# Cross-attention and a mixture of experts: score bursts over four row groups, merges by three and two, and products of the identity ahead of the first transposes

**Profile.** One profiled execution on the slowest core, in us unless ns is written; L12 is line 12 of the kernel. 1 busy time (PEld: TensorE's weight loads), 2 busy tenths in 40 slices (PEclk: granted clock), 3 DMA queues, 4 the chain that ended last, 5 costly groups with the idle time before them and its releaser, 6 DMA issues.

```text
span 182.1 us, 3778 instructions
## 1 busy us (share of the span) xinstructions
PE 167.4 (92%) x1481; PEld 134.9 (74%) x1481; DVE 105.7 (58%) x224; ACT 80.7 (44%) x163; POOL 54.1 (30%) x93
## 2 busy tenths in 40 slices
PE   0699999998899999999999999799999999999972
PEld 0466777686778877777878788588888888888862
DVE  3777675765523665546544874568385549444453
ACT  2362264553045455666676456165346422222230
POOL 4265000531322564545756702435000000000000
PEclk9999999999759999999999999999999999999998
DMA  6999910000000000000000000750000188000003
GB/s 157 281 223 289 260 24 2 5 1 4 0 7 0 0 7 0 5 0 5 2 4 0 0 4 23 258 185 4 2 0 0 30 257 296 1 0 0 4 0 115
DMA packets 13041, 11.18 MB, mean 61 GB/s; under 512 B 6456, under 2 KB 10448, under 8 KB 13024
## 3 DMA queue, kind: packets, MB, share of 16 engines
q1 hardware_dynamic: 9584, 7.14, 14.3%
q0 software_dynamic: 544, 2.10, 4.2%
q10 hardware_dynamic: 2896, 1.70, 3.7%
HBM read 9.79 MB, written 1.08 MB: 60 GB/s over the span
## 4 chain that ended last, share of the span: by engine, by line
PE 87%; DVE 5%; issue 2%; DMA 2%; ACT 1%; POOL 1%; DVEq 0%; ACTq 0%
PE bank L803 38%; PE bank L1095 11%; PE bank L916 10%; PE bank L923 8%; PE bank L1032 4%; PE bank L901 4%; PE bank L981 2%; DMA x_sb<-in_x 2%; PE bank L849 2%; PE bank L832 2%; PE bank L884 1%; PE bank L992 1%; PE bank L1013 1%; PE bank L946 1%; DVE x_sb L655 1%
## 5 line engine op out<-in xcount | busy, mean ns | idle before, releaser
L293 POOL TENSOR_SCALAR_AFFINE_SELECT probsT<-probsT 128x512 f32<-128x512 f32 x32 | 19.8, 638 | 40.8 <-ACT probsT L391 40.8
L594 DVE TENSOR_REDUCE m_sb<-bank 128x4 f32<-128x512 f32 x32 | 20.6, 685 | 17.8 <-PE bank L916 17.8
L391 ACT ACTIVATE probsT<-bank 128x512 f32<-128x512 f32 x32 | 17.9, 590 | 29.0 <-PE bank L923 29.0
L316 ACT ACTIVATE h_hi<-h_f 128x512 fp32r<-128x512 f32 x16 | 10.1, 632 | 36.5 <-PE bank L1095 25.3
L803 PE MATMUL bank<-xT_hi,up_hi 128*128 128x512 f32 x64 | 26.0, 406 | 0.0
L916 PE MATMUL bank<-k_f,q_f 32*128 32x128 f32 x256 | 25.4, 291 | 0.0
L803 PE MATMUL bank<-xT_hi,up_lo 128*128 128x512 f32 x64 | 25.3, 395 | 0.0
L803 PE MATMUL bank<-xT_lo,up_hi 128*128 128x512 f32 x64 | 25.3, 395 | 0.0
L923 PE MATMUL bank<-q_f,k_f 32*128 32x128 f32 x256 | 24.3, 282 | 0.0
L916 PEld LDWEIGHTS bank<-k_f,q_f 32*128 32x128 f32 x256 | 19.2, 193 | 6.6 <-issue 6.6
L677 DVE TENSOR_TENSOR h_lo<-h_f,h_hi 128x512 fp32r<-128x512 f32 x16 | 11.5, 720 | 19.1 <-ACT h_hi L316 19.0
(11 more groups left out here) (137 smaller groups left out, 288.9 us busy)
## 6 DMA issues: line engine op xcount, KB each, us to landing
probsT<-weights SPq DMA_DIRECT2D x16, 256.0 KB, 5.5
x_sb<-in_x SPq DMA_DIRECT2D x4, 256.0 KB, 4.7
up_w<-in_L_ffn_gate_up_proj ACTq DMA_DIRECT2D x1, 1024.0 KB, 11.2
up_w<-in_L_ffn_gate_up_proj POOLq DMA_DIRECT2D x1, 1024.0 KB, 7.5
dn_w<-in_L_ffn_down_proj POOLq DMA_DIRECT2D x1, 1024.0 KB, 9.4
out<-x_sb SPq DMA_DIRECT2D x4, 256.0 KB, 2.5
ctx_sb<-in_ctx ACTq DMA_DIRECT2D x2, 128.0 KB, 5.9
wq_raw<-in_L_xattn_Wq ACTq DMA_DIRECT2D x1, 256.0 KB, 6.4
```

What stands on the lines that cost most here:

```text
L293: pool.affine_select(out=ch, in_=ch, compare_op=ALU.is_ge, fill=0.0, base=0, pattern=[[0, 4], [1, P]], channel_multiplier=-1).then_inc(S_( ...
L316: act.activation(out_, in_, ACT.Copy, scale=scale).then_inc(S_(done), 1)
L391: act.activation(probsT[:, b % 2, 4 * c:4 * c + 4, :].rearrange("p h n -> p (h n)"), bank[2 + c % 2][:, :], ACT.Exp).then_inc(S_("exp_done ...
L594: dve.reduce_max(m_sb[:, b % 2, :].rearrange("p (u j t) -> p j u t", u=2, t=2)[:, c], S_BANK(b, c)[:, :].rearrange("p (u t n) -> p u t n", ...
```

**Timings so far.**

- median of 3 runs: 184.65 us (184.36 to 184.70)
- the profiled execution: 183.83 us
- its span, from the first to the last instruction: 182.1 us
- PE, PEld busy: 167.4, 134.9 us
- DVE, ACT, POOL busy: 105.7, 80.7, 54.1 us

**Reference program.**

```python
qp = layernorm(x) @ Wq.T
k, v = split(ctx_512 @ Wkv_expand.T)           # 16 heads of 16
scores = einsum('bhqd,bhkd->bhqk', qh, kh) / 4 # masked above the diagonal
x = x + (softmax(scores) @ vh) @ Wout.T
xf = layernorm(x)
logits = xf @ gate_weight.T + xf @ (2 * gate_lora_B @ gate_lora_A).T
w = top 2 of softmax(logits), divided by their sum
gates, h = split(xf @ gate_up_proj[e] + 2 * (xf @ gup_lora_A[e].T) @ gup_lora_B[e].T)
h = silu(gates) * h
out_e = h @ down_proj[e] + 2 * (h @ down_lora_A[e].T) @ down_lora_B[e].T
x = x + sum over the chosen e of w_e * out_e
```

**Modification.**

1. A burst takes two row groups of each kind, so four in all: `scores(b + 2, (0, 1), b, (2, 3))` and then `scores(b + 2, (2, 3), b, (0, 1))`. Exponentials and masks follow the new order (`T_ORDER`). The straight scores of blocks 0 and 1 alone are one burst each of all four row groups in banks 0 to 3, and the maxima of block 1 come in one piece.
2. `q_proj(2)` moves into block 0; `v_proj` is done for four blocks at once, ahead of the loop and in block 4; `x_T(2)` and `context_T(2)` come ahead of it. The transposes of the adapters use banks 4 and 5.
3. The 12 pieces are merged by 3 in blocks 0 and 1 and by 2 in blocks 5, 6 and 7 (before: 4, 4, and 2 in blocks 5 and 6). `on_T(0)` waits for `wo_ready` in place of six merges. On DVE `pair_stats(3)` moves behind the merges of block 0, `normalise_pair(3)` behind those of block 1.
4. 38 bf16 products of the identity with itself, 128 x 128, into bank 7, with no reader.
5. In the expert stage the gate runs one step further ahead than the up step.

```diff
+    T_ORDER = (2, 3, 0, 1)
+    MERGE_BANK = lambda n: (4, 6, 7)[n % 3] if n < 6 else (4, 6)[n % 2]
-    HIGHS = (0, 4, 1, 5, 2, 6, 8, 9, 3, 7, 10, 11)
-    HIGHS_AT = ((), (0,), (4, 1), (5,), (2,), (6,), (8, 9), ())
+    HIGHS = (0, 4, 1, 5, 2, 3, 6, 8, 9, 7, 10, 11)
+    HIGHS_AT = ((), (0,), (4, 1), (5,), (2,), (3,), (6,), (8,))
...
+        S_BANK = lambda b, j: bank[j if b < 2 else j % 2]
...
             for c in range(NC):
                 max_chunk(0, c)
             q_copy(1)
-            max_chunk(1, 0)
-            max_chunk(1, 1)
             k_copy(1)
+            for c in range(NC):
+                max_chunk(1, c)
+            context_dup(2)
...
                 if b in (0, 1):
-                    for n in range(4 * b, 4 * b + 4):
+                    for n in range(3 * b, 3 * b + 3):
                         merge(n)
+                if b == 0:
+                    pair_stats(3)
                 if b == 1:
+                    normalise_pair(3)
                     dve.wait_ge(S_("router_consts"), 1)
...
+                if b > GT:
+                    merge(2 * b - 4)
+                    merge(2 * b - 3)
                 if b >= 1:
                     softmax_divide(b - 1)
...
                     if s is not None:
-                        for j in js:
+                        for j in s_js:
...
                     if t is not None:
-                        for j in js:
+                        for j in t_js:
...
             def on_T(b):
                 pe.wait_ge(S_("oT_copied"), b + 1)
                 if b == 0:
-                    pe.wait_ge(S_("merged"), 6)
+                    pe.wait_ge(S_("wo_ready"), 1)
...
+            def fill(count):
+
+                for _ in range(count):
+                    pe.matmul(bank[7][:, 0:P], ident_b[:, :], ident_b[:, :], start=True, stop=True)
+
             pe.wait_ge(S_("ident_made"), 1)
 
+            fill(24)
             pe.wait_ge(ld["wkv"], 16)
             wkv_T(0)
+            fill(6)
             context_T(0)
+            fill(8)
             x_T(0)
...
-            scores(0, None, (0, 1))
             pe.wait_ge(S_("wkv_lo"), 2)
-            scores(0, None, (2, 3))
+            scores(0, (0, 1, 2, 3), None, ())
             q_proj(1)
+            k_proj(1)
             max_T(0)
-            scores(1, None, (0, 1))
-            k_proj(1)
-            v_proj((0,))
+            scores(1, (0, 1, 2, 3), None, ())
+            x_T(2)
+            context_T(2)
+            v_proj(0)
             lora_T(0)
             lora_T(1)
-            x_T(2)
-            context_T(2)
-            scores(1, None, (2, 3))
-            q_proj(2)
             for b in range(NT):
-                scores(b + 2 if b + 2 < NT else None, b, (0, 1))
+                scores(b + 2 if b + 2 < NT else None, (0, 1), b, (2, 3))
                 if b + 1 < NT:
                     max_T(b + 1)
                 if b == 0:
                     k_proj(2)
-                    v_proj((1,))
+                    q_proj(2)
...
             up_step(2)
+            gate_step(3)
             for n in range(NG * E):
                 if n + 3 < NG * E:
-                    gate_step(n + 3)
                     up_step(n + 3)
+                if n + 4 < NG * E:
+                    gate_step(n + 4)
```

More of the change, by code:

```diff
@@ L390, in exp_chunk @@
                     act.wait_ge(S_("pv_done"), b - 1)
-                act.activation(probsT[:, b % 2, 4 * c:4 * c + 4, :].rearrange("p h n -> p (h n)"),
-                               bank[2 + c % 2][:, :], ACT.Exp).then_inc(S_("exp_done"), 1)
+                j = T_ORDER[c]
+                act.activation(probsT[:, b % 2, 4 * j:4 * j + 4, :].rearrange("p h n -> p (h n)"),
+                               bank[2 + j % 2][:, :], ACT.Exp).then_inc(S_("exp_done"), 1)
             def oT_copy(b):
@@ L442, in _ @@
             k_copy(1)
+            input_copy(2)
+            context_copy(2)
             values(0)
             act.wait_ge(S_("lora_T"), 1)
[L445 to L448, removed]
+            copy(loraBT[:, 0, :, :].rearrange("p a n -> p (a n)"), bank[4][:, :], "upB_ready", LORA)
             for b in range(NT):
@@ L880, in v_proj, with scores @@
                     pe.wait_ge(S_("o_T_copied"), 3)
[L881 to L889, removed]
+                for t in range(GT):
+                    rows = slice(t % 2 * L, (t % 2 + 1) * L)
+                    last = pe.matmul(V_BANK(g, t % 2)[:, t // 2 * H:(t // 2 + 1) * H], cT[rows, tokens(g * GT + t)],
+                                     wkv_d[rows, H:2 * H], start=True, stop=True)
+                    if t >= 2:
+                        last.then_inc(S_(f"v_proj_{t % 2}"), 1)
+            def scores(s, s_js, t, t_js):
                 if s is not None:
-                    if js[0] == 0 and s % 2 == 0:
+                    if s_js[0] == 0 and s % 2 == 0:
                         for by in ("q_by_act", "q_by_dve", "k_by_act", "k_by_dve"):
                             pe.wait_ge(S_(by), 2 * (s // 2 + 1))
-                    for j in js:
+                    for j in s_js:
                         n = NC * s + j
-                        if s == 1 and j < 2:
-                            pe.wait_ge(S_("max_done"), j + 1)
-                        elif s:
-                            pe.wait_ge(S_("max_done"), n - 1)
+                        if s:
+                            pe.wait_ge(S_("max_done"), n - 3 if s == 1 else n - 1)
                         pe.matmul(S_BANK(s, j)[:, :], ident_b[:, :], causal[:, :, :].rearrange("p h n -> p (h n)"),
@@ L954, in lora_T @@
                         col = half * H + c * P
-                        last = pe.transpose(bank[2 + k][:, col:col + P], b_raw, ident[:, :])
+                        last = pe.transpose(bank[4 + k][:, col:col + P], b_raw, ident[:, :])
                 last.then_inc(S_("lora_T"), 1)
@@ L1168, in _ @@
                     o_T_(b - 2)
-                scores(b + 2 if b + 2 < NT else None, b, (2, 3))
+                scores(b + 2 if b + 2 < NT else None, (2, 3), b, (0, 1))
                 if b == 0:
@@ L1173, in _ @@
                     pe.wait_ge(S_("k_by_act"), 6)
-                    pe.wait_ge(S_("k_by_dve"), 6)
-                    pe.wait_ge(S_("v_ready"), 4)
-                    lora_products(range(4))
+                    pe.wait_ge(S_("q_by_act"), 6)
+                    pe.wait_ge(S_("q_by_dve"), 6)
+                    lora_products(range(3))
                 if b == 1:
@@ L1179, in _ @@
                     pe.wait_ge(S_("mT_copied"), 3)
-                    pe.wait_ge(S_("wo_ready"), 1)
                     pe.wait_ge(S_("wr_lo_ready"), 1)
-                    lora_products(range(4, 8))
+                    lora_products(range(3, 6))
                 if b == 2:
@@ L1187, in _ @@
                 if b == GT:
-                    v_proj((2, 3))
-                if b in (GT + 1, GT + 2):
+                    v_proj(1)
+                if b > GT:
                     pe.wait_ge(S_("oT_copied"), b)
-                    pe.wait_ge(S_("mT_copied"), b + 2)
+                    pe.wait_ge(S_("mT_copied"), min(b + 2, NT))
                     pe.wait_ge(S_("o_T_copied"), b - 1)
-                    lora_products(range(2 * b - 2, 2 * b))
+                    lora_products(range(2 * b - 4, 2 * b - 2))
                 if b == NT - 1:
```

107 lines of the change are left out of this document (46 added, 61 removed).

**Forecast.** TensorE was taken as the bound: 12.9 + 5.0 + 0.4 - 0.35 - 1.9 - 0.85 = 15.2 us gained, 13.5 after 1.7 for another clock fall. From the 184.65 median that gave 171.1 us, range 167.5 to 177.

**Outcome.** The kernel now needs 6.9% less time.

Four executions of the changed kernel took 170.61, 170.97, 172.19 and 172.39 us, median 171.58; four of the kernel before took 183.2 to 184.7, median 184.5. The ratio is 0.931, interval 0.924 to 0.938. 171.1 was predicted, with 167.5 to 177.0 as the range. The profiled execution is the one of 172.39, with a span of 170.6. Every ratio in this document counts only executions within 1.5% of the fastest of their kernel, on both sides, so it can differ from the quotient of the medians.

The account below looks back on a forecast made before the run.

Parts of the forecast that it names:

- Bursts: Attention stage: 12 mixed bursts over four row groups fall from 1.98 to 1.09 us each, 10.7 us together.
- The scores of blocks 0 and 1 alone: Start of attention: these scores go from two bursts per block to one, 2.2 us gained.
- The rival that weight loads bind: Attention bursts: loads come only every 0.056 us, bursts keep their length, 4.2 us stay, 180.4 us; chance 0.12.
- The rival of a slower turnaround: Attention: TensorE stands some 0.4 us after each shorter burst, 4.8 us given back, 175.9 us; chance 0.12.
- Up to the expert stage: All ahead of the expert stage: 12.9 + 5.0 + 0.4 - 0.35 - 1.9 us gained, before any further clock fall.
- New waits: Blocks 0 to 2: TensorE waits for maxima, mT_copy and late DVE work, 1.9 us lost in sum.
- What moves to the last blocks: Last attention blocks: another adapter product pair and two merges move there, net loss 0.35 us.
- The low stretch: Behind on_T(0)'s merge wait, 47.60 to 54.40 at half clock: it goes with the wait, giving 3.4 us back.
- One more fall: Attention stage: a lighter loaded TensorE lets the clock fall once more, costing 1.7 us.
- the two places named: Where the extra clock fall might come: a stretch such as block 2, or behind the first projection; 1.7 us.
- The fills: Kernel start: 38 identity products raise the clock earlier, so q_f and the first scores come 0.4 us sooner.
- Gate one step ahead: Expert stage: about 0.1 us lost in each of 10 steps, less 0.15, 0.85 us; bounds 0 and 2.5.

Follow-up runs that it names:

- e4: Changed kernel with straight and transposed scores of a burst in the same two row groups again; 180.42 us, ratio 0.999.
- e11: Changed kernel with the gate step in its old order, run once more for a profile at the usual clock; 167.07 us, ratio 0.926.
- e12: Kernel before with 24 identity products filling TensorE's wait ahead of on_T(0); 180.3 us, ratio 0.978.
- e5: Changed kernel with silu(n + 2) ahead of h_high(n + 1) on ACT; 165.69 us, ratio 0.917.
- e7: Changed kernel with on_T(0) waiting for six merges again; 174.42 us, ratio 0.947.
- e2: Changed kernel without the 38 identity products; 171.25 us.
- e6: Changed kernel with 30 more identity products between context_T(1) and the first scores; 170.89 us, ratio 0.928.
- e8: Kernel before with the 38 identity products alone; 184.2 us beside 183.8.
- e1: Changed kernel with gate and up steps in the old order; 168.63 us, ratio 0.928.
- e14: Kernel before with the bursts over four row groups alone; 173.27 us, ratio 0.955.
- e3: Kernel before with the gate step one ahead as the only edit; 187.16 us, ratio 1.017.
- e9: Changed kernel with silu ahead of h_high on ACT and 30 more identity products before the first scores; 165.92 us, ratio 0.919.

**Why the prediction was right, by its steps.**

The time was right, and partly by luck: one term was far too small, and others that came out better made it good.

- **Bursts.** A whole burst was to fall by 0.89 and fell by 0.87 (1.98 to 1.11). e4 measures 9.4 us for the twelve, new waits included, where 10.7 less waits was foreseen. The scores of blocks 0 and 1 alone, 2.2 more, were not measured apart; in the chain of the kernel after, block 1's 32 instructions take 1.10 us at 22.09, where two bursts took 1.09 each. The rival that weight loads bind is excluded: four loads start every 0.11 us, one every 0.028. The Trainium skill (TensorE: Matmul & The Clock Gate, Part 3) says that loads overlap products of another row group, and four row groups did gain what that rule gives. The Trainium skill (TensorE: Matmul & The Clock Gate, LDWEIGHTS) puts a load of 128 columns at 107 ns; with one load every 28 ns, that price binds no burst here. The rival of a slower turnaround is out too: behind block 4's first burst no product waits for maxima or exponentials.
- **Up to the expert stage.** Predicted without a further fall: 12.9 + 5.0 + 0.4 - 0.35 - 1.9 = 16.05 us. In e11, at a full clock, the wT copy stands at 93.18, which is 17.0 ahead of 110.16; in the profiled execution after, with its fall, 15.2. Up to 0.7 of that can be the start of the profiled execution before, whose first scores came later than in the others (15.24 for 14.58 in e12). New waits in e5's profile, at a full clock, each beside what was foreseen: none over 0.1 for the fourth maximum (0.5); 0.15 for mT ahead of q_proj(2) (0.3); 0.50 for maxima ahead of block 1's first burst (0.3); 0.41 for maxima ahead of block 2's second (0.8); and 0.33 for k_f ahead of block 4's first (not foreseen). In all 1.4 for 1.9.
- **What moves to the last blocks.** The loss of 0.35 us was not measured apart.
- **The low stretch.** 3.4 was the price, worked out from its row; e12 measures 3.1 between profiles and 4.1 between medians. That the wait brings it about was only argued. e12 (wait filled, no fall in five of six) and e7 (wait put back, fall back) show that it mostly does at this place; both change only what TensorE does ahead of on_T(0). It is not the only cause: e4's profiled execution fell near there without it.
- **One more fall.** Foreseen at 1.7. It came in two of four executions, costs 1.5, and stands behind the first projection, one of the two places named. The prediction gave as its ground a TensorE with less to do; e2 and e6 show what it hangs on there: the 1.79 us stop, which the fills themselves had made longer. How many of four executions have it is chance.
- **The fills.** The 0.4 us that they were to bring the first scores forward can't be told from what the start varies: with them the scores begin at 14.68 (after) and 14.70 (e8), without them at 14.79 (e2), 14.58 (e12) and 15.24 (before). When the clock holds, the changed kernel is 0.4 below e2 (170.8 for 171.25); when it falls, 1 above. In the median, nothing.
- **Gate one step ahead: the mis-sized term.** "A loss of 1.0, less 0.15: 0.85 us", with 0 to 2.5 as bounds; measured 3.8 (e1, e11) by the time, 3.76 by the stage. The 0.1 per step was nearly right (2.93 for 2.80). So were the idle time that gate(4) fills, and the wait that gives it back one step later: 1.2 foreseen, 1.04 measured at 106.94. Missed were three irregular places, at 122.36 (0.3 us), 128.13 (1.29) and 138.13 (0.74), 2.3 of the 2.9 by which the term was too small. The waits that TensorE's timeline names:

```profile
106.94 0.50 PE L798 MATMUL bank<-xT_hi,up_hi 128*128 128x512 f32 x1 [1.04 <-ACT silu L410]
128.13 0.50 PE L798 MATMUL bank<-xT_hi,up_hi 128*128 128x512 f32 x1 [1.29 <-ACT silu L410]
138.13 0.50 PE L798 MATMUL bank<-xT_hi,up_hi 128*128 128x512 f32 x1 [0.74 <-ACT silu L410]
```

Ahead of 128.13 ACT has to load a table between the exponential of group 1's routing logits and silu, as ACT's timeline of the kernel after shows:

```profile
125.54 0.63 ACT L318 ACTIVATE h_hi<-h_f 128x512 fp32r<-128x512 f32 x1 [1.69 <-PE bank L1087]
126.19 1.28 ACT L410 ACT_TABLE_LOAD   x1
127.48 0.60 ACT L410 ACTIVATE silu<-bank 128x512 f32<-128x512 f32 x1
```

h_high waits for the down step, the load of 1.28 us follows it, and then silu: the gate behind stands 1.29 us. Before, the gate that needs this silu came at least 4.21 us behind the end of that down step (a gate, an up and a down step); now only an up step, 1.40, lies between. The Trainium skill (ScalarE: Activation LUTs, What ACT_TABLE_LOAD costs) says that each change between sets costs a load of about 1.28 us and 1.38 us to drain; the load agrees with the row, a drain doesn't show: it starts 0.02 behind h_high's end. Ahead of 138.13 h_high itself waits for the transfer of group 1's weights (3.79 us in the chain), and silu, behind it in ACT's order, with it. Ahead of 122.36 h_high starts 0.35 us behind the end of its down step, for a reason that the profile doesn't show. The prediction named what queued behind the gate on TensorE, and took what stands ahead of silu on ACT from one steady step.

Worked out between the profiled executions: 15.2 us gained up to the expert stage where 16.05 - 1.7 = 14.35 were foreseen, 3.8 lost in it where 0.85 were, so 11.4 (183.83 to 172.39) for 13.5. Between the medians it is 12.9, because half the executions after have no fall and because the profiled one of before was below its median. So of the gate's error of 2.9 us, 0.85 was made good by the attention stage and 1.5 by which executions make up the two medians, which is luck.

What is not settled: why a fall comes in some executions and not in others of one kernel, what brings it in e4 where nothing waits, why e14's low stretch is half as long and e3's and e8's half as long again as that of before, and the 1 us between e3's loss (2.7) and e1's (3.8). e3's executions ran at 0.97 to 0.98, those of before beside it between 0.96 and 0.98.

**What to carry to other kernels.**

Small products with K of 32 gain from standing in all four row groups at once; here that took each burst from 1.98 to 1.11 us, and an edit of a few lines (e14) brought more than half of what the best version gains. When an instruction is moved ahead, take every irregular step of the producer's queue (a table load, a wait for a transfer), not the steady one: the consumer's new place is free only where each of them ends in time, and the mend can be a swap in the producer's order, as in e5. An idle wait of TensorE costs what it lasts and often a low clock behind it; products that nobody reads can save the second part even where the first can't be saved (4.1 us in e12). Work sped up ahead of a release that another engine sets only makes the wait longer (0.53 us without the fills, 1.79 with them).

**What the runs showed of the hardware.**

- Loads of 128 columns in four row groups: four per 0.11 us, with products of 128 columns under way in all four groups; in two groups four per 0.22.
- Stops of TensorE of 1.57 (before), 1.78 (e14), 1.79 (after), 2.01 (e4) and 2.38 us (e7) were each followed by a granted clock of 1.2 GHz, for 6.8, 3.4, 3.4, 3.4 and 3.4 us. Not every stop was: the one of 1.86 us ahead of 14.70 in e8 was followed by none, four of 39 executions of the kernel before kept the full clock, and the start with the 1.79 us stop had a fall in 6 of 18. With reader-less products in the stop (0.29 us idle left in e12) five of six executions kept the full clock, and in e6 and e9, where they leave 0.3 or less, all twelve.
- A fall without a stop: in e4's profiled execution 10.2 us at 1.2 GHz, behind 22 us in which TensorE never stood longer than 0.30.
- 24 products of 128 columns took 2.57 us at the start of the kernel after (2.10 to 4.67), 0.107 each, and in e12 24 took 1.35 at the full clock (44.42 to 45.77), 0.056 each: the start runs at the low level, though the trace's first record of the clock stands only at 7.82.
- A load of ACT's tables took 1.28 us and started 0.02 behind the end of the activation ahead of it.
